# Layer norm sums of layers 1 to 3: channel chunks added on GpSimd, one product each for mean and variance, and another place for them in layer 3

## The edit

In layers 1 to 3 GpSimd adds the four channel chunks of x in two instructions (chunks 0, 1 plus 2, 3 and then the two halves) into a new tile `xs`, and in the same way the four chunks of the squares in place. The mean and the variance are then one product each. In layers 1 and 2 their place in TensorE's order stays; in layer 3 the mean moves ahead of the projection `f0` and the variance ahead of `V0`, with ScalarE's squaring placed behind the first `f` copy and VectorE's centring ahead of the four `split.low`. GpSimd's adds for x of a block stand behind those for the squares of the block before; in layer 2 both stand behind the sending of a block's rows. The whole diff:

```diff
--- before.py
+++ after.py
@@ -138,6 +138,7 @@
         self.ln_var, self.ln_std, self.ln_rstd, self.xn_ready = (
             tally("ln_var"), tally("ln_std"), tally("ln_rstd"), tally("xn_ready"))
         self.split_a, self.split_v = tally("split_a"), tally("split_v")
+        self.x_summed, self.sq_summed = tally("x_summed"), tally("sq_summed")
 
 
 class Norm:
@@ -155,12 +156,19 @@
         self.rstd = sb("rstd", [P, TB])
         self.both = [sb(f"xn_{n}_", [P, C, TB]) for n in range(buffers)]
         self.xn = self.both[0]
+        self.pooled = layer > 0
+        if self.pooled:
+            self.xs = sb("xs", [P, 2, TB])
 
     def xn_of(self, p):
         return self.both[p % len(self.both)]
 
     def count(self, b):
         return NB * (self.layer - self.core.start) + b + 1
+
+    def sums(self, b):
+
+        return 2 * (NB * (self.layer - max(self.core.start, 1)) + b)
 
     def tensor(self, pe, b):
         self.tensor_mean(pe, b)
@@ -170,8 +178,29 @@
     def wait_ready(self, pe, b):
         pe.wait_ge(self.core.xn_ready.sem, self.count(b))
 
+    def pool_x(self, pool, b):
+
+        k = self.core
+        cols, done = slice(b * TB, (b + 1) * TB), self.sums(b)
+        pool.wait_ge(k.ln_mean.sem, self.count(b) - 1)
+        pool.tensor_tensor(self.xs[:, :, :], k.x[:, 0:2, cols], k.x[:, 2:4, cols], ALU.add).then_inc(k.x_summed.sem, 1)
+        pool.wait_ge(k.x_summed.sem, done + 1)
+        pool.tensor_tensor(self.xs[:, 0, :], self.xs[:, 0, :], self.xs[:, 1, :], ALU.add).then_inc(k.x_summed.sem, 1)
+
+    def pool_squares(self, pool, b, p=0):
+
+        k, sq, done = self.core, self.xn_of(p), self.sums(b)
+        pool.wait_ge(k.ln_squared.sem, self.count(b))
+        pool.tensor_tensor(sq[:, 0:2, :], sq[:, 0:2, :], sq[:, 2:4, :], ALU.add).then_inc(k.sq_summed.sem, 1)
+        pool.wait_ge(k.sq_summed.sem, done + 1)
+        pool.tensor_tensor(sq[:, 0, :], sq[:, 0, :], sq[:, 1, :], ALU.add).then_inc(k.sq_summed.sem, 1)
+
     def tensor_mean(self, pe, b):
         k = self.core
+        if self.pooled:
+            pe.wait_ge(k.x_summed.sem, self.sums(b) + 2)
+            pe.matmul(k.ps[:, 0, :], k.mean_w[:, :], self.xs[:, 0, :], start=True, stop=True).then_inc(k.ln_mean.sem, 1)
+            return
         for c in range(C):
             m = pe.matmul(k.ps[:, 0, :], k.mean_w[:, :], k.x[:, c, bass.ds(b * TB, TB)],
                           start=c == 0, stop=c == C - 1)
@@ -179,28 +208,47 @@
 
     def tensor_var(self, pe, b, p=0):
         k = self.core
+        if self.pooled:
+            pe.wait_ge(k.sq_summed.sem, self.sums(b) + 2)
+            pe.matmul(k.ps[:, 1, :], k.mean_w[:, :], self.xn_of(p)[:, 0, :], start=True, stop=True)\
+                .then_inc(k.ln_var.sem, 1)
+            return
         pe.wait_ge(k.ln_squared.sem, self.count(b))
         for c in range(C):
             m = pe.matmul(k.ps[:, 1, :], k.mean_w[:, :], self.xn_of(p)[:, c, :], start=c == 0, stop=c == C - 1)
         m.then_inc(k.ln_var.sem, 1)
 
     def scalar(self, act, b, meanwhile=None, p=0):
+        self.scalar_square(act, b, p)
+        if meanwhile:
+            meanwhile()
+        self.scalar_root(act, b)
+
+    def scalar_square(self, act, b, p=0):
         k = self.core
         act.wait_ge(k.ln_centred.sem, self.count(b))
         act.activation(self.xn_of(p)[:, :, :], self.xc[:, :, :], ACT.Square).then_inc(k.ln_squared.sem, 1)
+
+    def scalar_root(self, act, b):
+        k = self.core
+        act.wait_ge(k.ln_var.sem, self.count(b))
+        act.activation(self.std[:, :], k.ps[:, 1, :], ACT.Sqrt, bias=k.eps[:, 0:1]).then_inc(k.ln_std.sem, 1)
+
+    def vector(self, dve, b, meanwhile=None, p=0):
+        self.vector_centre(dve, b)
         if meanwhile:
             meanwhile()
-        act.wait_ge(k.ln_var.sem, self.count(b))
-        act.activation(self.std[:, :], k.ps[:, 1, :], ACT.Sqrt, bias=k.eps[:, 0:1]).then_inc(k.ln_std.sem, 1)
-
-    def vector(self, dve, b, meanwhile=None, p=0):
+        self.vector_scale(dve, b, p)
+
+    def vector_centre(self, dve, b):
         k = self.core
         dve.wait_ge(k.ln_mean.sem, self.count(b))
         dve.tensor_tensor(self.xc[:, :, :], k.x[:, :, bass.ds(b * TB, TB)],
                           k.ps[:, 0, :].unsqueeze(1).to_broadcast([P, C, TB]), ALU.subtract)\
            .then_inc(k.ln_centred.sem, 1)
-        if meanwhile:
-            meanwhile()
+
+    def vector_scale(self, dve, b, p=0):
+        k = self.core
         dve.wait_ge(k.ln_std.sem, self.count(b))
         dve.reciprocal(self.rstd[:, :], self.std[:, :]).then_inc(k.ln_rstd.sem, 1)
         dve.wait_ge(k.ln_rstd.sem, self.count(b))
@@ -1330,6 +1378,12 @@
 
             norm.vector(dve, 0)
             each_block(dve, body, first_apart=True)
+
+        @block.gpsimd
+        def _(pool):
+            for b in range(NB):
+                norm.pool_x(pool, b)
+                norm.pool_squares(pool, b)
 
     grp.close()
     split.close()
@@ -1632,7 +1686,9 @@
 
         @block.gpsimd
         def _(pool):
+            norm.pool_x(pool, 0)
             route.masks(pool)
+            norm.pool_squares(pool, 0)
 
             for t in range(TT):
                 if t % TPB == 0:
@@ -1643,6 +1699,9 @@
                         out=io["slots_x"], out_offset=bass.IndirectOffsetOnAxis(ap=route.slot_in[:, c, t:t + 1], axis=0),
                         in_=rows[:, t, :], in_offset=None, bounds_check=SLOTS - 1, oob_is_err=False)\
                         .then_inc(sent.sem, 16)
+                if t % TPB == TPB - 1 and t + 1 < TT:
+                    norm.pool_x(pool, (t + 1) // TPB)
+                    norm.pool_squares(pool, (t + 1) // TPB)
             pool.wait_ge(sent.sem, 16 * TT * TOPK)
     grp.close()
     route.close()
@@ -1913,9 +1972,9 @@
                 grp.wait_block(pe, b)
                 norm.wait_ready(pe, b)
                 for g, name in enumerate(order):
+                    if more and name == "f0":
+                        norm.tensor_mean(pe, b + 1)
                     if more and name == "V0":
-                        norm.tensor_mean(pe, b + 1)
-                    if more and name == "V3":
                         norm.tensor_var(pe, b + 1, 1 - p)
                     if name == "k0":
                         pe.wait_ge(k.loaded.sem, k.loaded.base)
@@ -1988,13 +2047,15 @@
                     act.activation(fq[:, n % 2, :], k.ps[:, grp.bank(g), :], ACT.Copy).then_inc(k.emptied_a.sem, 1)
                     grp.wait_emptied(act, b, g)
                     split.high(act, b, 8 + n, fq[:, n % 2, :])
+                    if more and n == 0:
+                        norm.scalar_square(act, b + 1, 1 - p)
                 split.wait_free(act, b, 12)
                 grp.wait_filled(act, b, at["kT"])
                 act.activation(kT[:, :], k.ps[0:DH, grp.bank(at["kT"]), :], ACT.Copy).then_inc(k.emptied_a.sem, 1)
                 grp.wait_emptied(act, b, at["kT"])
                 split.high(act, b, 12, kT[:, :], DH)
                 if more:
-                    norm.scalar(act, b + 1, p=1 - p)
+                    norm.scalar_root(act, b + 1)
 
             norm.scalar(act, 0)
             each_pair(act, body)
@@ -2038,11 +2099,13 @@
                         chain.link(dve.tensor_reduce(dst.rearrange("p a d -> p (a d)"),
                                                      prod[:, :].rearrange("p (h d) -> p d h", d=DH), X_AXIS, ALU.add))
                 dve.memset(gsum[:, 0:1], 0.0).then_inc(k_ready.sem, 1)
+                if more:
+                    norm.vector_centre(dve, b + 1)
                 for n in range(C):
                     split.low(dve, b, 8 + n, fq[:, n % 2, :])
                 split.low(dve, b, 12, kT[:, :], DH)
                 if more:
-                    norm.vector(dve, b + 1, p=1 - p)
+                    norm.vector_scale(dve, b + 1, 1 - p)
                 dve.wait_ge(k.loaded.sem, k.loaded.base)
                 for t in range(TPB):
                     g = at[f"V{t}"]
@@ -2053,6 +2116,12 @@
 
             norm.vector(dve, 0)
             each_pair(dve, body)
+
+        @block.gpsimd
+        def _(pool):
+            for b in range(NB):
+                norm.pool_x(pool, b)
+                norm.pool_squares(pool, b, b % 2)
     grp.close()
     split.close()
     k.v_chain.base += 2 + NB * per_block
```

## The computation

```python
def _layernorm(x, axis=-1, eps=1e-05):
    m = jnp.mean(x, axis=axis, keepdims=True)
    v = jnp.var(x, axis=axis, keepdims=True)
    return (x - m) / jnp.sqrt(v + eps)

# the same for L0 .. L3; L0 = gated scan + table weights, L1 = latent attention + quantised FFN,
# L2 = attention + mixture of experts, L3 = attention + top-1 gated shared attention
xn = _layernorm(x)
x = x + attn_ref(xn, ...) + ffn_ref(xn, ...)
```

## Baseline

| | |
|---|---|
| device time, median of 3 | 4584.69 us (4583.07 to 4593.23) |
| the profiled execution, own time / span | 4577.66 / 4575.9 us |
| TensorE (PE) busy | 4068.7 us, 89% of the span |
| VectorE (DVE) busy | 2065.5 us, 45% |
| ScalarE (ACT) busy | 1324.0 us, 29% |
| GpSimd (POOL) busy | 189.6 us, 4% |
| mean granted TensorE clock | 0.935 of full speed |

### Profiler output for the unedited kernel

How to read it: one execution, slowest core, us unless ns; L and a number is a source line. 1 busy time by engine, 2 the same in 40 slices (tenths; PEclk the granted TensorE clock), 3 DMA queues, 4 the chain that set the end, 5 groups by cost and what they waited for, 6 DMA issues and landing times. The chain is left out here.

```text
span 4575.9 us, 51980 instructions
## 1 busy us (share of the span) xinstructions
PE 4068.7 (89%) x20024; PEld 1705.8 (37%) x20024; DVE 2065.5 (45%) x3969; ACT 1324.0 (29%) x1885; POOL 189.6 (4%) x274
## 2 busy tenths in 40 slices
PE   6668999899997997999998559996889999999998
PEld 2223444344443321444457424442223333333333
DVE  7785000121122772222212344444666666776661
ACT  6775000111110452111112111110334444444442
POOL 0000000000000100111100320000000000000000
PEclk8788999999998896999999769997999999999999
DMA  3014000200001202000059741212120210001000
GB/s 107 28 37 168 27 9 0 89 10 14 14 14 23 37 15 80 35 20 15 12 215 354 245 157 61 69 63 77 48 52 20 52 29 23 23 15 28 22 4 37
DMA packets 131193, 268.60 MB, mean 59 GB/s; under 512 B 19541, under 2 KB 62421, under 8 KB 128561
## 3 DMA queue, kind: packets, MB, share of 16 engines
q1 hardware_dynamic: 107312, 216.70, 14.9%
q0 software_dynamic: 12288, 28.21, 2.1%
q10 hardware_dynamic: 11392, 20.98, 1.2%
HBM read 182.11 MB, written 89.06 MB: 59 GB/s over the span
## 5 line engine op out<-in xcount | busy, mean ns | idle before, releaser
L975 DVE TENSOR_REDUCE part_max<-ps 128x1 f32<-128x512 f32 (+2 forms) x1600 | 898.1, 604 | 481.5 <-PE ps L868 475.1
L956 ACT ACTIVATE expT<-ps 128x1024 f32<-128x1024 f32 (+3 forms) x800 | 672.9, 893 | 968.8 <-PE ps L903 822.0
L868 PE MATMUL ps<-kst,qst 128*128 128x512 bf16 (+4 forms) x1600 | 482.0, 363 | 41.7 <-DVE part_max L975 39.4
L897 PE MATMUL ps<-qf,kf 32*128 32x512 f32 (+6 forms) x3200 | 423.1, 599 | 20.6 <-ACT expT L956 10.0
L235 PE MATMUL ps<-xn,wa 128*128 128x512 f32 x768 | 350.1, 617 | 81.3 <-issue 57.5
L235 PE MATMUL ps<-xn,wf 128*128 128x512 f32 x832 | 360.9, 595 | 10.7 <-DVE wf L1315 10.7
L235 PE MATMUL ps<-xn_in,wf 128*128 128x512 f32 (+1 forms) x704 | 306.2, 597 | 24.2 <-DMA xn_in<-xn_saved 21.5
L917 PE MATMUL ps<-expT,ones 128*32 128x512 f32 (+3 forms) x2560 | 293.3, 530 | 0.0
L386 ACT ACTIVATE cand<-bit,table,step 128x264 f32<-128x264 int32 x512 | 259.2, 594 | 58.9 <-DVE bit L421 58.9
L235 PEld LDWEIGHTS ps<-xn,wa 128*128 128x128 f32 x768 | 151.7, 199 | 278.7 <-issue 256.4
L868 PEld LDWEIGHTS ps<-kst,qst 128*128 128x128 bf16 (+1 forms) x1600 | 134.5, 99 | 304.5 <-DVE part_max L975 234.6
(11 more groups left out here) (240 smaller groups left out, 4143.8 us busy)
## 6 DMA issues: line engine op xcount, KB each, us to landing
w_exp<-in_L_we SPq DMA_DIRECT2D x64, 768.0 KB, 5.5
slots_x<-zero SPq DMA_DIRECT2D x4, 4096.0 KB, 29.2
xe<-slots_x SPq DMA_DIRECT2D x64, 256.0 KB, 7.4
slots_y<-ye ACTq DMA_DIRECT2D x64, 256.0 KB, 6.5
qst<-q_p SPq DMA_DIRECT2D x128, 128.0 KB, 3.1
q_p<-halves SPq DMA_DIRECT2D x36, 256.0 KB, 2.7
idx<-in_L_idx SPq DMA_DIRECT2D x68, 132.0 KB, 2.1
wf<-in_L_wq SPq DMA_DIRECT2D x3, 2816.0 KB, 17.4
```

What stands on the lines that cost most here:

```text
L868: pe.matmul(k.ps[:, bank, 0:width], qst[0:K_M, b % 2, g, i * P:(i + 1) * P], kst[0:K_M, keys, 0 if quads[u].shared else g, c * TB:c * TB + ...
L897: m = pe.matmul(k.ps[:, g, cols], kf[at:at + K_S, keys, j * P:(j + 1) * P], qf[at:at + K_S, slot, cols], start=not diagonal, stop=not whol ...
L956: act.activation(expT[:, s % 2, heads, span(s)], k.ps[:, heads, span(s)], ACT.Exp, scale=scale).then_inc(exp_done.sem, 1)
L975: dve.tensor_reduce(part_max[:, b % 2, TPB * g + i, c:c + 1], k.ps[:, bank, 0:width], X_AXIS, ALU.max).then_inc(max_emptied.sem, 1)
```

## Timing with the edit

New time over old: 0.9863, so faster.

The changed kernel took 4520.06 us (median of 4, 4516.89 to 4521.09) against 4583.88 us for the kernel before (median of 4, 4575.65 to 4593.23): a ratio of 0.9863, 95% interval 0.985 to 0.9876. The profiled executions have spans of 4575.9 and 4515.1 us, 60.8 us apart.

A forecast was written before the change was run, and what follows sets the result against it. TensorE was taken to bound the first stages of layers 1 to 3. Gains of 31 us (layers 1 and 2) and 33 (layer 3), less 3 at the starts, made 61 us: 4524 us, between 4508 and 4544.

The forecast's parts named there:

- The fewer matmuls in layers 1 and 2: Six inner boundaries of layers 1 and 2: mean and variance take two matmuls instead of eight, 31 us gained.
- Layer 3: Three boundaries of layer 3: shorter products and most of the wait gone, some 10 us each plus 1 to 2; 33 us.
- the matmuls behind the wait: Layer 3's boundaries: the slow 32 matmuls behind the gap (15.82 us) may go too, 1 to 2 us more each.
- GpSimd's adds fit the time that was free: Layer 1's block end: two adds of 1536 elements in all take 2.5 to 5.1 us, against 5.0 us of slack.
- The starts: First block of layers 1 to 3: both sums exposed, 5 to 10 us against 5 or more saved; 3 us lost in all.
- The way to a slower kernel: POOL's adds or VectorE-POOL hold-ups at SBUF: 15 us a pair, TensorE waiting at boundaries and starts; about 4650 us; slower with 0.03.

## Review

### Why the prediction was right

The forecast was 4524 us, from 31 us for fewer matmuls in layers 1 and 2, 33 us in layer 3 and 3 us lost at the layers' starts. The measured time was 4520.06 us, against 4583.88 before. In the traces the first two terms came to 24.8 and 37.0 us gained and the third to 1.2 lost, 60.6 in all. The mechanism was as forecast, but that the sum of 61 us was met so closely is luck: the terms missed by -6.2, +4.0 and +1.8 us, and these misses cancelled.

**The main cause: TensorE is the bound in these stages, and its order became shorter.** Mean and variance took eight matmuls each and take two, which at 0.43 us a matmul is 5.15 us a block. In layer 3 TensorE also no longer stands still: 5.45 us of waiting at each block boundary became 0.78. (At the boundaries of layers 1 and 2 it waits about 1 us for VectorE's last write to x, before and after alike; the forecast had no wait there.) An inner block runs from the first projection of a block to that of the next, three to a layer. The nine of layers 1, 2 and 3 together went from 1127.5 to 1065.7 us. With the fewer matmuls alone, in layer 3's old order, they took 1087.2 us; with the new order alone and eight matmuls for every sum, 1109.5 us. So the matmuls are worth 40 us and the order 18 us; of the 3.4 us that the two have only together some 2.4 are the clock behind layer 3's `gate`, below.

**The fewer matmuls in layers 1 and 2: forecast 31 us, measured 24.8.** The mechanism was right and the size too large. In layer 1 a block gained 4.4 to 4.8 us instead of 5.15: the eight matmuls of the mean had covered VectorE's last multiplication of the hidden layer, and the two don't. In one block of the kernel after:

```profile
1263.32 1.02 PE L202 MATMUL ps<-xs,mean_w 128*128 128x512 f32 x2
...
1263.53 0.75 DVE L1369 SCALAR_TENSOR_TENSOR h<-ps,s_hid,sg 128x512 f32<-128x512 f32 x1 [6.12 <-PE ps L283]
```

The output projection that waits for that multiplication begins at 1264.41, 1.09 us behind the mean's first matmul, where two matmuls back to back take 0.86. In layer 2 the gains were 4.3, 1.6 and 4.9 us. The first inner block begins at the lower clock, for 10.5 us after the change and for 9.2 before, and the 1.6 is the clock's doing too. Before, TensorE kept its full 2.4 GHz into block 1 (blocks are counted from 0); after, the clock fell to 1.2 GHz behind the same idle gap of 0.97 us and while the router's products of 64 columns ran. The rows are those of the stretches at the start of that block: length, busy us and instructions of PE, PEld, DVE, ACT and POOL, granted clock, DMA share, GB/s. The first is of the kernel before, the second of the kernel after.

```profile
1960.10:1969.00 8.90, 8.90 (x57) 6.99 (x58) 1.37 (x4) 2.06 (x4) 0.00 (x0) 1.00 0.00 0
```

```profile
1944.97:1954.00 9.03, 9.03 (x49) 8.57 (x50) 1.37 (x4) 2.25 (x4) 0.00 (x0) 0.63 0.00 0
```

In the kernel before, the next block began slowly in the same way (granted clock 0.63 in its first 9 us) and took 127.3 us instead of 124.1, so the fall costs about 3.2 us and comes without the change too. Why it comes in one block and not in another is not settled.

**Layer 3: forecast 33 us, measured 37.0.** The inner blocks gained 9.7, 13.8 and 13.5 us. 5.15 is the fewer matmuls and 4.67 the wait; together that is the first one's whole gain. In the others 2.3 and 2.0 us came from the matmuls behind the wait, which no longer begin at the lower clock (16.29 and 15.98 us for 32 before, at a granted clock of 0.86 the first of them; 14.00 after, at 1.00); the forecast had allowed 1 to 2 us for that. The last 1.5 to 1.7 us were not foreseen. Amid its projections layer 3 has one named `gate`, of 32 products of 16 columns. Behind it the clock fell in the kernel before (granted 0.54 in the 3.3 us after it in block 1), and in blocks 1 and 2 of the kernel after it did not (1.00). The four matmuls that follow `gate` in block 1, before and after:

```profile
2850.86 3.50 PE L1931 MATMUL ps<-plain,rot 128*128 128x512 f32 x4
```

```profile
2818.75 1.96 PE L1990 MATMUL ps<-plain,rot 128*128 128x512 f32 x4
```

With only the new order or only the fewer matmuls they took 3.38 and 3.30 us in that block. Why the two together keep the clock up there is not settled.

**GpSimd's adds fit the time that was free: right.** They were estimated at 2.5 to 5.1 us for the two adds of a sum from a copy's price, against 5.0 us of room in layer 1; the two took 3.7. With one more add of 2.3 us in every block the starts and inner blocks together took 11.9 us longer, of which 6.8 at the three starts; with the adds left out (each product then reads chunk 0 alone) the inner blocks took what they take with them, 1065.9 against 1065.7 us in all, and five of the nine agree within 0.11 us one by one.

**The starts: forecast 3 us lost, measured 1.2.** A start runs from the last write to x in the layer before to the first projection of block 0. Layer 1's grew by 2.70 us; those of layers 2 and 3 fell by 0.57 and 0.95. What the fewer matmuls save there depends on the clock they had run at. In layer 1 the mean took 3.67 us and the variance 5.40 before the change; in layer 3 both ran largely at the lower clock (granted 0.57 and 0.60) and took far more than the 3.60 us of a running block:

```profile
2678.37 6.42 PE L176 MATMUL ps<-x,mean_w 128*128 128x512 f32 x8 [1.05 <-PEq L1760]
2689.17 6.15 PE L184 MATMUL ps<-xn,mean_w 128*128 128x512 f32 x8 [4.39 <-ACT xn L190]
```

After the change they take 2.07 us each there, and wait for GpSimd's adds instead:

```profile
2662.87 2.07 PE L202 MATMUL ps<-xs,mean_w 128*128 128x512 f32 x2 [4.76 <-POOL xs L188]
2673.09 2.07 PE L213 MATMUL ps<-xn,mean_w 128*128 128x512 f32 x2 [8.15 <-POOL xn L196]
```

In layer 2 VectorE waits for a load at the start, behind which the first pair of adds hides; most of the 0.6 us is that this load came 0.4 us sooner. Without any adds the three starts were 7.6, 3.6 and 7.5 us shorter, 18.7 in all, where the forecast had 5 to 10 for each.

**The way to a slower kernel, GpSimd and VectorE holding each other up until a pair takes 15 us, did not come about**, though they do hold each other up. (The 4650 us forecast for it is also less than its terms give: 90 us at nine boundaries and 60 at three starts on top of 4524 are 4674.) In layer 3, where both work at once:

```profile
2759.66 2.36 POOL L194 TENSOR_TENSOR xn<-xn 128x1024 f32<-128x1024 f32 x1 [82.98 <-ACT xn L230]
...
2761.25 1.32 DVE L654 TENSOR_TENSOR halves<-fq,halves 128x512 bf16<-128x512 f32 x1 [2.74 <-ACT halves L650]
2762.10 1.59 POOL L196 TENSOR_TENSOR xn<-xn 128x512 f32<-128x512 f32 x1
```

Of layer 3's 52 such subtractions on VectorE five take 1.32 to 1.86 us in the kernel after; the rest take 0.69, and with GpSimd's adds left out all 52 take 0.68 to 0.69. Here one starts while GpSimd adds, and ends 0.55 us after GpSimd is done; GpSimd's next add, begun while the subtraction ran, takes 1.59 us instead of 1.26. The Trainium skill ("SBUF — State Buffer", Who interferes with whom) says that a VectorE instruction with two SBUF inputs and a GpSimd instruction that reads SBUF exclude each other, and that the one that comes second waits for the whole of the other; the rows agree, with the waiting inside the time of the instruction that waits. It cost nothing here, as both had time to spare: layer 3's second inner block took 96.05 us with the adds and without them.

### What to carry to other kernels

A sum over chunks that TensorE takes as one product per chunk can be added up on an idle engine first, and where TensorE is the bound the saving shows almost in full (here 40 of 46 us), if the adds fit between the last input and the place where the product is due: read both ends of that slack from the timeline, and expect the price in the open where there is no other work, as at a layer's start. Before counting a shorter instruction group in full, look at what it covered: the next instruction may wait for another engine that the longer group had hidden. When a norm or another serial chain ends a block, place its first link so far ahead that the projections behind it are longer than the chain; that took away 4.67 us of idle time and up to 2.3 us at the lower clock at each boundary.

### What the runs showed of the hardware that was not expected

An idle gap of the same 0.97 us, followed by the same products of 64 columns, left TensorE at its full clock in one block of layer 2 (granted 1.00 over 9 us) and let it fall to 1.2 GHz for much of that time in the next (0.63), at about 3.2 us a time. A gain of 5 us a block can therefore show as 1.6 us in one block and 4.9 in its neighbour, and the sum over the blocks is to be judged. How the activity before each block decides it, no run here shows.
